# Encoder loaded in two halves behind both x, and one encoder key block ahead of the first attention's keys and queries

### What does this kernel compute?

```python
# layer 0
ln_out = layernorm(hidden_states, ln1_s, ln1_b)
q, k, v = jnp.split(ln_out @ w_qkv + b_qkv, 3, axis=-1)
ctx = merge_heads(attention(split_heads(q), split_heads(k), split_heads(v), ltor_mask))
x = hidden_states + ctx @ w_ao + b_ao
ln_out = layernorm(x, ln2_s, ln2_b)
q = ln_out @ w_q + b_q
k, v = jnp.split(encoder_states @ w_kv + b_kv, 2, axis=-1)
ctx = merge_heads(attention(split_heads(q), split_heads(k), split_heads(v), cross_mask))
x = x + ctx @ w_co + b_co
x = x + gelu(layernorm(x, ln3_s, ln3_b) @ w1 + b1) @ w2 + b2
# layer 1: layernorm, cross-attention (keys and values of ctx), residual, layernorm, gelu block, residual
...
```

### What was edited?

The encoder array with the column vectors is loaded in two transfers: features 0 to 255 first (256 KB), then the others with the vectors (304 KB). Each has a semaphore. Both x are loaded ahead of them. The product of a whole chunk with the encoder waits for the second half ahead of its third part only. The table is a new one: at its head one `K1` block stands ahead of all `K0` and `Q0`, and the other three come later, between the parts of the first attention; the rest of the table is reordered too, with other splits on GpSimd.

```diff
-    Gx0 Ge0 Gh0 X0.0 N0.0 Gx1 X0.1 N0.1 D1 WQ0.0 WQ0.2* Gw0 Gw1 Gh1 Z0.0 Gm0 K1.0 Z0.1 WQ0.1 K1.3 Gh2 Gw2 Gr0 Gw3
-    Gw4 C0.0 Gw5 WK0.0* Gw6 K1.2 WV0.3 Gw7 Gr1 Gw8 Gw9 WQ0.3 Gw10 Gw11 C0.1 C0.2 C0.3 WK0.2 Q0.2 Gw12 Gw13 Gw14
-    Gw15 Gh3 B0.1 Q0.1 WV1.0 B0.0* WK0.3 K0.0 Gw16 Q0.0 Gw17 WK0.1* WV0.0 K0.2 WV0.1* Q0.3 WV0.2 K0.3 WV1.2 Gr2
-    WV1.3 K0.1 V0.1.0 WV1.1* S0.0 D0 M0.0 E0.0 V0.1.1 M0.1 E0.1 S0.1 M0.2 V0.1.2 R0.0 M0.3 E0.2 E0.3 Gw18 R0.1
-    V0.0.0 R0.2* V0.0.1 V0.0.2 K1.1 V0.0.3 Gk0 Gh4 Gw19 V1.0.0 T0.0 M0.4 R0.3* T0.1 T0.2 D2 A0.0 A0.1 Gw20 O0.0.0
...
+    Gx0 X0.0 Gx1 X0.1 N0.1 Ge0 Ge1 N0.0 Z0.0 Gh0 Z0.1 C0.0 WK0.1* Gw0 WQ0.1* WK0.2 K1.0 Gm0 WQ0.3 WK0.3 Gw1 Gw2
+    WV0.3 WK0.0 Gw3 Gw4 C0.1 D1 Gw5 K0.1 Gw6 Gw7 Gw8 WV0.1 WQ0.2 WV0.2 Gw9 WQ0.0* Gw10 Gw11 Gw12 Gw13 Q0.1 D0 K0.2
+    Q0.3 WV0.0* WV1.0 B0.1* Gr0 Gr1 Gh1 Gw14 K0.3 Gr2 K0.0 WV1.2 Gw15 Gh2 Gw16 Gw17 Q0.2 Q0.0 S0.0 V0.0.0 M0.0
+    M0.1 E0.0 E0.1 V0.1.0 K1.1 R0.0* Gw18 Gk0 M0.2 E0.2 R0.1* V0.0.1 V0.0.2 K1.2 M0.3 Gw19 Gw20 Gh3 Gw21 Gh4 Gh5
+    C0.2 R0.2* Gw22 V0.0.3 T0.0* Gh6 E0.3 T0.1 R0.3 S0.1 C0.3 A0.0 A0.1 WV1.1* M0.4 T0.2 T0.3 WV1.3* V1.0.0 A0.2
+    A0.3 Gh7 K1.3 M0.5 Gr3 O0.0.0 O0.0.1 Gw23 Gh8 O0.0.2 B0.0 M0.6 M0.7 O0.0.3 E0.4 E0.5 Gw24 V0.1.1 WK2.0* E0.6
...
-        enc_loaded = sem("enc_loaded")
+        enc_loaded = [sem(f"enc_loaded{i}") for i in range(2)]
...
-            def load_encoder(_):
-                sp.dma_start(enc_cols[:], a["enc_cols"]).then_inc(enc_loaded, 16)
+            def load_encoder(half):
+                part = slice(0, HALF * TOK) if half == 0 else slice(HALF * TOK, KC * TOK + N_COLS)
+                sp.dma_start(enc_cols[:, part], a["enc_cols"][:, part]).then_inc(enc_loaded[half], 16)
...
-            def whole_columns(dst, name, src, tokens):
+            def whole_columns(dst, name, src, tokens, second=None):
                 n = WHOLE_AT[name]
                 w = n % WHOLE_SLOTS
                 pe.wait_ge(whole_loaded[w], 16 * (n // WHOLE_SLOTS + 1))
                 for c in range(KC):
+                    if second and c == HALF:
+                        pe.wait_ge(*second)
...
-                    pe.wait_ge(enc_loaded, 16)
+                    pe.wait_ge(enc_loaded[0], 16)
                     await_bank(step)
-                    whole_columns(bank(step)[:, 0:TOK], step, enc_raw, slice(0, TOK)).then_inc(c_full, 1)
+                    whole_columns(bank(step)[:, 0:TOK], step, enc_raw, slice(0, TOK), (enc_loaded[1], 16)).then_inc(c_full, 1)
...
-                act.wait_ge(enc_loaded, 16)
+                act.wait_ge(enc_loaded[c // HALF], 16)
                 nc.scalar.activation(enc_hi[:, c, :], enc_raw[:, c, :], ACT.Copy).then_inc(enc_hi_done, 1)
```

More of the change, by code:

```diff
@@ new lines @@
+    V1.0.1 Gh9 V0.1.2 Gh10 E0.7 Gh11 Gh12 Gw25 X1.0 N1.0 Gw26 V1.0.2 Gw27 R0.4* R0.5* V1.0.3 Gr4 Z1.0 WV2.0 Gw28
+    Gw29 Gw30 R0.6* R0.7 V0.1.3 T0.4 WV2.2* P1.0 T0.5 T0.6* Gh13 S1.0 Gw31 Gw32 WK2.1 A0.4 A0.5 M1.0 A0.6 B1.0*
+    M1.1 T0.7 Gw33 O0.1.0 O0.1.1 E1.0 E1.1 A0.7 O0.1.2 O0.1.3 R1.0 D2 K2.1 Gw34 V2.0.0 X1.1 M1.2 N1.1 E1.2 R1.1
+    WV2.3* R1.2 V1.1.0 V1.1.1 V1.1.2 Z1.1 M1.3 WH0.1 WK2.3 T1.0 WK2.2 T1.1 Gr5 Gh14 Gw35 WH0.2* T1.2* P1.1 A1.0
+    Gh15 Gw36 Gw37 WV2.1 Gw38 Gw39 Gh16 Gw40 A1.1 A1.2 Gw41 Gw42 E1.3 R1.3* S1.1 M1.4 M1.5 E1.4 E1.5 K2.0 R1.4
@@ new lines @@
+    M1.6 R1.5* K2.2 K2.3 Gw43 Gw44 T1.3 V1.1.3 E1.6 O1.0.0 V2.0.1 M1.7 Gw45 E1.7 T1.4 Gw46 R1.6* O1.0.1 Gw47 T1.5*
+    V2.0.2 A1.3 A1.4 A1.5 B1.1* WH0.0 R1.7* O1.0.2 WF0.2* O1.0.3 X2.0 T1.6 N2.0 O1.1.0 T1.7 O1.1.1 A1.6 A1.7 Z2.0
+    WF0.1* O1.1.2 O1.1.3 V2.1.0 V2.1.1 V2.1.2 X2.1 N2.1 WF0.0 Z2.1 V2.1.3 WH0.4* V2.0.3 WH0.6 H0.0 Gw48 Gw49 WH0.8
+    WH0.3 WH0.7* WF0.3 Gw50 Gw51 Gr6 Gh17 H0.1 H0.2 WF0.4 WH0.9* WH0.10 F0.0.0 WF0.5 H0.3 F0.0.1 WH0.5 WF0.6
+    WH0.12 H0.4 WF0.7* F0.1.1 F0.2.1 F0.1.0 F0.2.0 F0.3.0 WH0.13* Gh18 WF0.11 H0.5 H0.6 H0.7 H0.8 Gr7 WF0.12 H0.9
@@ new lines @@
+    WH0.11* H0.10 F0.4.0 WH0.14* F0.3.1 Gw52 WF0.8 WF0.13* Gw53 Gw54 F0.5.0 F0.4.1 F0.5.1 F0.6.1 WF0.9* WH0.15*
+    F0.7.1 WF0.10* WO2.0* WF0.15* H0.11 WO2.1* H0.12 F0.6.0 H0.13 H0.14 F0.7.0 Gw55 Gw56 Gw57 F0.8.0 H0.15 WF0.14*
+    F0.9.0 F0.10.0 Gw58 F0.11.0 WO2.2* F0.12.0 Gw59 F0.13.0 F0.14.0 F0.15.0 B2.0 X3.0 N3.0 B3.0 F0.8.1 F0.9.1 Gw60
+    F0.10.1 F0.11.1 F0.12.1 WH1.5 WF1.1 Gw61 Gh19 Z3.0 F0.13.1 WH1.9* F0.14.1 B2.1 WO2.3* F0.15.1 Gh20 Gw62 Gw63
+    X3.1 WH1.4 N3.1 Gw64 P2.0 Z3.1 S2.0 M2.0 M2.1 E2.0 B3.1* M2.2 E2.1 R2.0* M2.3 R2.1* P2.1 T2.0* E2.2 E2.3 R2.2*
@@ new lines @@
+    S2.1 M2.4 E2.4 R2.3* A2.0 T2.1 T2.2* T2.3 M2.5 M2.6 R2.4* Gw65 Gw66 Gh21 A2.1 A2.2 A2.3 Gw67 Gw68 Gw69 Gw70
+    Gh22 Gh23 O2.0.0 M2.7 E2.5 O2.0.1 O2.0.2 E2.6 R2.5 Gw71 R2.6 E2.7 R2.7* O2.0.3 X4.0 T2.4 T2.5 T2.6 WF1.2* A2.4
+    T2.7 A2.5 A2.6 Gw72 Gw73 A2.7 O2.1.0 O2.1.1 N4.0 WF1.0 WH1.8 Z4.0* O2.1.2 O2.1.3 X4.1 J1.0.0 J1.1.0 N4.1
+    J1.2.0 Gw74 F1.0.0 Z4.1 F1.1.0 F1.2.0 WF1.3* WH1.7* WH1.6 WH1.11* WF1.6 H1.4 Gw75 Gw76 Gw77 Gw78 Gw79 J1.3.0
+    H1.5 H1.6 J1.0.1 Gw80 WH1.10 J1.1.1 J1.2.1 WF1.4* J1.3.1 F1.0.1 F1.1.1 WF1.14* F1.3.0 H1.7 H1.8 H1.9 WH1.12
@@ L89 @@
+    F1.2.1 H1.10 WF1.5 F1.3.1 WH1.14* WF1.11 Gw81 Gw82 WF1.9 H1.11 WH1.13* WF1.8 F1.4.0 F1.5.0 WF1.7* WF1.12
+    F1.4.1 H1.12 F1.5.1 WF1.15* H1.13 WF1.13 WF1.10* F1.6.1 B4.0* F1.6.0 F1.7.0 F1.8.0 F1.7.1 F1.8.1 F1.9.1 Gw83
+    F1.10.1 F1.11.1 F1.9.0 F1.10.0 F1.12.1 WH1.15 H1.14 H1.15 F1.11.0 F1.12.0 F1.13.1 B4.1 F1.14.1 F1.15.1 F1.13.0
+    X5.1 F1.14.0 F1.15.0 X5.0 Gw84 Gw85 Gw86 Gw87
 """)
@@ L619, in keys_queries @@
                 act.wait_ge(c_full, nth(COLUMNS, step))
-                act.wait_ge(*(cols_scaled, 1) if kind == "Q" else (enc_loaded, 16))
+                act.wait_ge(*(cols_scaled, 1) if kind == "Q" else (enc_loaded[1], 16))
                 at = COL[f"b{kind.lower()}{g}"] + c
@@ L659, in norm @@
                 if l == 0:
-                    act.wait_ge(enc_loaded, 16)
+                    act.wait_ge(enc_loaded[1], 16)
                 if l % 2:
@@ L827, in norm @@
                 if l == 0:
-                    dve.wait_ge(enc_loaded, 16)
+                    dve.wait_ge(enc_loaded[1], 16)
                 if l % 2:
```

### What does the profiler show before the change?

How to read it: one execution, slowest core, us unless ns; L and a number is a source line. 1 busy time by engine, 2 the same in 40 slices (tenths; PEclk the granted TensorE clock), 3 DMA queues, 4 the chain that set the end, 5 groups by cost and what they waited for, 6 DMA issues and landing times.

```text
span 226.6 us, 4723 instructions; the slowest of 8 cores (223.5 to 226.6 us)
## 1 busy us (share of the span) xinstructions
PE 205.1 (90%) x1544; PEld 170.3 (75%) x1544; DVE 173.0 (76%) x503; ACT 132.5 (58%) x388; POOL 90.5 (40%) x81
## 2 busy tenths in 40 slices
PE   0788989898997999998999999998599999999994
PEld 0568968555856886478998989878466899989983
DVE  1294799999798597889978298578798689897433
ACT  2166768767586498349372555349998266662220
POOL 2032450313604522738342652780535429650020
PEclk9999999999999999999999999999999999999999
DMA  5999985933342601893786348652041223930002
GB/s 127 284 165 312 321 224 184 389 133 135 106 125 57 211 22 28 180 300 101 229 288 181 107 133 244 216 175 59 1 142 48 93 49 93 274 99 0 1 3 93
DMA packets 18456, 33.62 MB, mean 148 GB/s; under 512 B 2176, under 2 KB 2560, under 8 KB 18432
## 3 DMA queue, kind: packets, MB, share of 16 engines
q1 hardware_dynamic: 18432, 33.32, 49.3%
HBM read 32.78 MB, written 0.52 MB: 147 GB/s over the span
## 4 chain that ended last, share of the span: by engine, by line
PE 67%; DVE 9%; ACT 8%; DMA 6%; SPq 4%; issue 4%; DVEq 0%; ACTq 0%
PE bank L464 9%; PE bank L465 8%; PE bank L466 8%; PE bank L444 7%; PE bank L449 7%; PE bank L446 7%; PE bank L457 7%; PE bank L559 7%; DMA w_stage<-in_weights 6%; ACT probs L641 5%; PE bank L530 3%; PE bank L543 3%; SPq L384 2%; DVE probs L786 2%; DVE probs L781 1%
## 5 line engine op out<-in xcount | busy, mean ns | idle before, releaser
L887 POOL TENSOR_TENSOR w_lo<-w_stage,w_hi 128x512 fp32r<-128x512 f32 x41 | 56.7, 1396 | 61.1 <-ACT w_hi L610 61.0
L610 ACT ACTIVATE w_hi<-w_stage 128x512 fp32r<-128x512 f32 x88 | 51.8, 626 | 32.2 <-DMA w_stage<-in_weights 13.9
L742 DVE TENSOR_TENSOR w_lo<-w_stage,w_hi 128x512 fp32r<-128x512 f32 x47 | 41.7, 906 | 7.3 <-ACT w_hi L610 7.3
L641 ACT ACTIVATE probs<-probs,mn 128x128 f32<-128x128 f32 x96 | 37.2, 392 | 6.4 <-DVE mn L786 6.2
L895 POOL TENSOR_TENSOR probs<-probs,rsum 128x512 f32<-128x512 f32 x14 | 14.4, 1040 | 36.9 <-DVE rsum L794 36.9
L464 PE MATMUL bank<-w_hi,h_hi 128*128 128x512 f32 x72 | 28.8, 400 | 0.0
L465 PE MATMUL bank<-w_lo,h_hi 128*128 128x512 f32 x72 | 28.2, 391 | 0.0
L466 PE MATMUL bank<-w_hi,h_lo 128*128 128x512 f32 x72 | 28.1, 390 | 0.0
L677 ACT ACTIVATE probs<-bank,enc_cols 128x256 f32<-128x256 f32 (+1 forms) x36 | 15.7, 448 | 20.7 <-PE bank L449 13.3
L444 PE MATMUL bank<-src_hi,w_hi 128*128 128x256 f32 x144 | 23.7, 287 | 2.0 <-POOL w_lo L887 0.9
L855 DVE CAST h_hi<-probs 128x256 fp32r<-128x256 f32 (+1 forms) x36 | 16.5, 457 | 11.9 <-ACT probs L677 11.7
(11 more groups left out here) (77 smaller groups left out, 338.5 us busy)
## 6 DMA issues: line engine op xcount, KB each, us to landing
w_stage<-in_weights SPq DMA_DIRECT2D x88, 256.0 KB, 4.9
w_whole<-in_whole SPq DMA_DIRECT2D x24, 256.0 KB, 6.1
rows<-in_rows SPq DMA_DIRECT2D x8, 256.0 KB, 7.9
enc_cols<-in_enc_cols SPq DMA_DIRECT2D x1, 560.0 KB, 6.2
x<-in_x SPq DMA_DIRECT2D x2, 256.0 KB, 5.5
out<-x SPq DMA_DIRECT2D x1, 256.0 KB, 2.2
out<-x SPq DMA_DIRECT2D x2, 128.0 KB, 1.8
masks<-in_masks SPq DMA_DIRECT2D x1, 192.0 KB, 8.4
```

What stands on the lines that cost most here:

```text
L610: nc.scalar.activation(w_hi[:, n % SLOTS, :], w_stage[:, n % STAGES, :], ACT.Copy).then_inc(w_hi_done, 1)
L641: e = nc.scalar.activation(part, part, ACT.Exp, bias=mn[:, t, j:j + 1], scale=-1.0, accum_out=sums[:, t, j:j + 1])
L742: nc.vector.tensor_tensor(w_lo[:, n % SLOTS, :], w_stage[:, n % STAGES, :], w_hi[:, n % SLOTS, :].bitcast(F32), ALU.subtract).then_inc(w_l ...
L887: nc.gpsimd.tensor_tensor(w_lo[:, n % SLOTS, :], w_stage[:, n % STAGES, :], w_hi[:, n % SLOTS, :].bitcast(F32), ALU.subtract).then_inc(w_l ...
```

### What were the times without the change?

| what | us |
|---|---|
| median of 3 runs | 229.74 (229.43 to 230.23) |
| the profiled execution's own time | 228.41 |
| its span on the slowest core | 226.6 |
| TensorE busy | 205.1 |
| VectorE busy | 173.0 |
| ScalarE busy | 132.5 |
| GpSimd busy | 90.5 |

### What did the forecast say?

TensorE was taken to bound the kernel, busy 205.1 of 226.6 us. The sum was 229.7 - 1.0 us, with half of 1.2 us perhaps on top and something lost in the middle: 228.8 us, range 226.6 to 231.2.

### Did it help?

Run time stayed within half a per cent, down by 0.48%.

The changed kernel takes 228.31 us (median of 20 runs, 227.78 to 229.92), the kernel before 229.51 us in the same comparison (median of 20, 228.40 to 231.75 and one of 245.55). The ratio is 0.9952, 95% interval 0.9933 to 0.9970: faster by 0.5%, or 1.2 us.

The account below looks back on a forecast made before the run.

Parts of the forecast that it names:

- the first encoder key block starts at 9.85 us: Head: first whole chunk lands at 9.85 us, not 8.19; the half-rate block then ends near 13.6 us.
- the first attention's own key and query blocks at 13.6 us: Head: the first attention's key and query blocks begin at 13.6 us and not at 16.76 us.
- First scores at 27 us, 4.5 us earlier: First attention: scores move from 31.38 us to about 27 us, as 4.5 us of work is put off.
- The value share's 0.7 us: Head: one value share of 0.7 us, put off along with two encoder key blocks of 3.8 us.
- waits of 1.2 us for split weights: Among the first attention's key and query blocks: these waits may go, half of the 1.2 us perhaps counted as gain.
- the 2.6 us in which TensorE idles from 32 to 60 us: First attention, 32 to 60 us: masking and exponentials that start earlier save about 1 us of TensorE's 2.6 us idle.
- nothing for the second layer: Third attention, 140 to 165 us: 4.0 us of TensorE idle time, little reordered by the new table; no gain counted.
- something lost in the reordered middle: Reordered middle of the kernel: an unsized loss, set against the gains in the sum.
- The forecast's strongest way to end slower: Head: late weight chunks for eight blocks, 2 us more idle, nothing won back, 231.5 us; chance of slower 0.28.

Follow-up runs that it names:

- number 8: The kernel before with only the changed load order at its head, measured again in more rounds; the whole kernel took 243 us, no execution having all cores near full clock.

### Why was the prediction right on the whole, and which terms were wrong?

The measured time, 228.31 us (229.51 before, ratio 0.9952, 0.9933 to 0.9970), lies near the forecast of 228.8 us and within its range. The main cause is that the second x is there early: VectorE takes it up at 4.75 us and not at 9.85, and TensorE starts the first attention's key and query blocks at 13.15 us and not at 16.76. With the old load order put back into the changed kernel it took 231.94 us, and 232.1 us with the first weights rounded earlier, in place of 228.31. On the cores compared, both at full clock, TensorE starts the first feed-forward block at 99.21 us and not at 102.57, with the same steps done, and the later part of the new table gives 2.0 of these 3.4 us back.

- **Forecast: the first encoder key block starts at 9.85 us, at half rate, and the first attention's own key and query blocks at 13.6 us in place of 16.76.** Right. Measured 9.96 us, 3.75 us long, and 13.15 us. What makes it possible is the second x, which VectorE takes up at 4.75 us and not at 9.85. With the old load order put back into the changed kernel it came at 10.33 us on one core, the own blocks started at 16.94 us there, and the kernel took 232.1 us, 1.7% more than the kernel before (1.0149 to 1.0187). So the new table without an early second x makes the kernel slower. That order with the first weights rounded late gave 231.94 us.
- **Forecast: first scores at 27 us, 4.5 us earlier, for which 4.5 us of work is put off.** Right, with 26.25 us on the core compared (25.8 to 27.2 on all). The value share's 0.7 us stands in none of the rows named for it; the trace of the kernel before has it from 30.30 to 31.16 us.
- **Forecast: of the waits of 1.2 us for split weights among the first key and query blocks, half may go.** They went whole on the core compared: 0.86 and 0.37 us before, none after.
- **Forecast: of the 2.6 us in which TensorE idles from 32 to 60 us, about 1 us is saved by the deferred work.** The mechanism was right, the size too small: idle time there fell to 0.08 us, so 2.5 us were saved. From 60 to 100 us 2.0 us of idle time came in its place, most of it a new wait of 2.28 us for the normalised x of the feed-forward block, which the forecast did not have. At that block's start TensorE was 3.4 us ahead, where the forecast's terms had made some 1.0 to 1.6. With two of the key blocks put back ahead in the changed kernel, the cores near full clock took 234.9 and 236.1 us, but TensorE waited 2.5 and 4.5 us there for a whole chunk whose load that edit had left too late, so this does not give the deferral's worth.
- **Forecast: nothing for the second layer, "something lost in the reordered middle".** This was the step that failed: the later part costs 1.97 us (+1.63, -0.84 and +1.18 us in the three parts behind the first feed-forward block's start). One cause is shown: a bias addition, 1.70 us on VectorE right ahead of the residual sum, made TensorE wait 1.28 us for the last normalised x of the first layer. With this one step moved to where VectorE was idle, the wait was gone, the part took 51.01 us and not 52.09, and two executions near full clock took 226.08 and 226.67 us. Of the first 1.63 us, 0.64 are a wait for the low part of the source that the kernel before had ahead of this line and not behind it. A wait of 0.65 us for the low part of the source, in the second layer's first split hidden block, is seen in the trace alone; it was not tried, and the rest of the last 1.18 us stays open.
- The two errors had opposite signs, 1.8 to 2.4 us too little gain at the head and about 2 us of loss left out. That the sum came out near is luck: neither error was foreseen, and they happen to be of one size.
- **The forecast was made from one core, the slowest.** Before the change each pair had an early and a late core, with median spans of 223.7 to 223.8 and 225.7 to 226.4 us in three comparisons; after it 225.2 and 225.8 us. So the change made the early cores slower by 1.4 to 1.5 us and the late ones faster by at most 0.6 us, and only the late ones count. The early cores had reached the first feed-forward block at 98.7 to 99.2 us already, so the head had nothing to win on them. That the kernel is faster rests on the 20 executions against 20, not on these spans.
- **The forecast's strongest way to end slower**, late weight chunks for eight blocks in a row, did not happen: on the core compared the blocks start from 13.15 us on, and the scores wait only 0.56 us, for the last query block's bias.

Of the two halves of the change, the load order is the one that the net gain can be put down to. With it alone in the old table the median spans of a pair's cores were 225.3 to 225.5 and 225.8 to 225.9 us, those of the changed kernel within 0.3 us, and the one execution with all cores near full clock took 227.96 us (the kernel before beside it 229.37). Its own gain in the slowest core's time stays open between 0.1 and 1.4 us. The deferral is seen at the head on full-clock cores: the first feed-forward block starts at 101.1 us on the one such core with the load order alone and at 98.8 to 99.5 us in the changed kernel. But on cores with a clock of 0.99 it starts at 99.9 to 101.5 us with the load order alone and at 99.9 to 101.1 us in the changed kernel (102.9 us on one with 0.985), and the rest of the new table is slower; no net gain of the deferral is shown. No run has the deferral in the old table.

### What carries over to other kernels?

A filler may be moved out of the head only if the work that takes its place has its input: with the second x late the new table was 1.7% slower than the kernel before. The early x did not need the new table, since alone it gave the same spans of the cores. After a table is reordered as a whole, cut both traces at steps where the same work is done and compare the parts; here it showed a gain of 3.4 us and a loss of 2.0 us behind a net of 1.2, and one step on VectorE that held over 1 us of the loss. Look at all cores ahead of the sum: the slowest one's head may not be that of its mate. When blocks are moved, look at which load each block that stayed now waits for.

### What did the runs show of the hardware that was not expected?

**Two cores of a pair are not served alike by their first transfers.** Before the change the second x reached VectorE at 8.16 us on core 7 and at 9.85 us on core 6 with the same program, and which core of a pair is the late one differed between executions (core 6 at 224.5 us and core 7 at 226.0, and later core 6 at 227.0 and core 7 at 223.2). The Trainium skill, page "HBM Reference", section "Specifications (TRN2)", states that the two cores of a pair share one memory's bandwidth. The traces agree that pairs belong together, with the 2.6 us between their cores; that the memory is what they contend for was not tried.

**A third granted clock, 0.81, came on pairs of cores.** Spans and clocks of number 8, the load order alone:

```profile
core 1: 225.3 us, clock 0.992
core 2: 241.1 us, clock 0.875
core 3: 239.8 us, clock 0.875
core 4: 240.7 us, clock 0.876
core 5: 241.2 us, clock 0.877
core 6: 225.9 us, clock 0.992
```

and its core 4 by stretch:

```profile
14.00:30.00 16.00, 16.00 (x114) 15.57 (x113) 13.19 (x21) 12.77 (x29) 5.56 (x4) 0.89 0.98 315
30.00:60.00 30.00, 29.57 (x225) 21.78 (x224) 24.88 (x106) 21.05 (x82) 7.75 (x8) 0.81 0.51 170
60.00:175.00 115.00, 111.30 (x757) 92.60 (x759) 80.12 (x236) 61.48 (x182) 46.99 (x39) 0.81 0.49 131
175.00:226.00 51.00, 49.95 (x389) 43.46 (x385) 42.85 (x119) 31.37 (x85) 24.63 (x21) 0.98 0.33 89
```

It is neither 1.2 nor 2.4 GHz: the clock fell while TensorE was busy without a gap, stayed at 0.81 of full speed for over 145 us and came back near 179 us, behind 8 us in which TensorE was busy for 5.65; it cost 15 us. The kernel before had it in 0 of 7, 5 of 6 and 5 of 11 executions of three comparisons, the load order alone in 12 of 13 and the changed kernel in none of 20; as the kernel before alone differs so much from one comparison to the next, it is not told here as an effect of any table. The Trainium skill, page "TensorE: Matmul & The Clock Gate", section "Seeing it yourself", describes a current limiter that takes a whole die to 13/16 of the clock. The level agrees (0.81); the extent does not, since cores 2 and 3 fell here while 0 and 1 of their die kept 0.99 to 1.00, and the measurement decides.

**A short wait was followed by half clock.** On core 2 of the changed kernel TensorE waited 2.12 us for the last query block's bias:

```profile
27.16 1.19 PE L522 MATMUL bank<-k_t,q_t 32*128 32x128 f32 x32 [2.12 <-ACT q_t L625]
```

On core 3 the same wait was 0.56 us and the clock stayed at 1.00. Core 2 had 0.89 in the stretch from 17 to 32 us, at 1.2 GHz for a part of it (0.50 from 29 to 31 us), and reached the first feed-forward block at 102.94 us where core 3 had 99.21.

The same happened ahead of that block on four cores. All eight waited 2.24 to 2.28 us there for the normalised x. Behind it cores 0, 1, 2 and 5 fell to a granted clock of 0.50 (on core 0 from 97 to 100 us) and started the block at 99.93, 101.14, 102.94 and 100.40 us; cores 3, 4, 6 and 7 stayed at 1.00 and started it at 98.80 to 99.54 us. So an equal wait was followed by half clock on some cores and not on others, and the traces do not show why. The three slowest cores of this execution are among the four.

**An addition on VectorE took 0.69 or 1.70 us.** On core 3 of the changed kernel the bias addition (128x512 float32) took 0.69 us at 142.90 us, where GpSimd was idle, and 1.70 us at 145.35 us, while GpSimd split weight chunks (145.22 to 148.18 us). The two in the moved place took 3.48 us together, again beside such splits. That GpSimd's work is the reason was not tried.
